# One order for a feed-forward, attention, feed-forward layer: side stages placed between feed-forward steps, and the output product added in the norm's buffer

## The diff under test

The feed-forward passes become unbroken lists `dense`: one for the first pass over double block 0, and one for the six half passes (up, down) that follow; every other step gets a place, counted in dense steps, and `Side.weave` puts it there. The attention units of the second double block are handed out at 1.45 to a step. `WO` adds into the norm's buffer LNX, from which `XS` stores the block to x2d and the next norm's sums read directly. A new step `YC` copies each down-projection tile from PSUM to a buffer Y, on which the spike steps work; the bank is free after the copy. `FIN` is split in two (`FIN`, `RST`), the subtraction of the attention norm is shared by VectorE and GpSimd, the two banks `g` are given out by which came free first, and the values' buffer VA overlaps its columns of ones.

```diff
+class Side:
+    def __init__(self):
+        self.steps = []
+    def add(self, at, *steps):
+        for step in steps:
+            self.steps.append((at, len(self.steps), step))
+    def weave(self, dense):
+        todo = [step for at, _, step in sorted(self.steps)]
+        places = [at for at, _, step in sorted(self.steps)]
+        order = []
+        k = 0
+        for n, steps in enumerate(dense):
+            while k < len(todo) and places[k] <= n:
+                order.append(todo[k])
+                k += 1
+            order += steps
+        return order + todo[k:]
+
+def up_pass(f, sb, lead):
+    blocks = (2 * sb, 2 * sb + 1)
+    fcs = [(blocks[0], fc) for fc in range(lead)] + [(blocks[1], fc) for fc in range(lead)]
+    for g in range(lead // 4, 8):
+        fcs += [(tb, fc) for tb in blocks for fc in range(4 * g, 4 * g + 4)]
+    return [[("UP", f, tb, fc, half)] for tb, fc in fcs for half in (0, 1)]
+
+def down_pass(f, sb):
...
+            if e == 7:
+                steps.append(("YC", f, tb, dc))
...
 def tile_order():
...
+    dense = []
+    first = up_pass(0, 1, 0)
+    first[0] += last
+    dense += first
+    down, last = down_pass(0, 1)
+    dense += down
+    first = up_pass(1, 0, 4)
...
+    side = Side()
+    for sb, rate in ((0, 1.0), (1, 1.45)):
+        base = 256 * sb
+        b = 2 * sb
...
+        side.add(base + 26, ("KV", b))
+        for oc in range(8):
+            side.add(base + 28 + 2 * (oc - oc // 3), ("Q", b, oc, 0), ("Q", b, oc, 1))
...
+        at = base + 76.0
+        for slot in attention_slots(sb):
+            if wo_at and at >= wo_at + 18 and not normed and begins_pair(slot):
+                normed = True
+                for dc in range(DC):
+                    side.add(at + 0.75 * dc, ("CS", 2, b, dc))
+                at += 8.0
...
+            side.add(at, *slot)
+            for step in slot:
+                if step == ("NMV", b, NP - 1):
+                    wo_at = 2 * math.ceil(at / 2) + 6.0
+                    for dc in range(DC):
+                        side.add(wo_at + 2 * dc, ("WO", b, dc), ("XS", b, dc))
+            at += 1 / rate
+        wo_at = 2 * math.ceil(at / 2) + 2.0
+        for dc in range(DC):
+            side.add(wo_at + 2 * dc, ("WO", b + 1, dc), ("XS", b + 1, dc))
+            side.add(wo_at + 2 * dc + 5, ("CS", 2, b + 1, dc))
...
+    return order + side.weave(dense) + last
...
         def free_of(key):
             if kind == "DN":
-                return v_sp, DN_NO[at]
+                return a_y, DN_NO[at]
...
         def vector_program(E):
                 elif kind == "SPK":
-                    y = g_bank(("DN", f, tb, dc))[:]
+                    y = Y[:]
                     if part == 0:
-                        E.wait_ge(t_dn, n)
+                        E.wait_ge(a_y, n)
...
                 elif kind == "WO":
                     _, tb, dc = step
-                    i = SX_NO[("WO", tb, dc)]
                     E.wait_ge(t_wo, WO_NO[(tb, dc)])
-                    E.wait_ge(sx_in[i % NSX], 16 * (i // NSX + 1))
-                    E.tensor_add(sx_t(i), g_bank(("WO", tb, dc))[:], sx_t(i)).then_inc(v_wo, 1)
+                    E.wait_ge(lx_in[dc], 16 * FIN_NO[(2, tb)])
+                    E.tensor_add(lnx_t(dc), g_bank(("WO", tb, dc))[:], lnx_t(dc)).then_inc(v_wo, 1)
...
         def scalar_program(E):
+                elif kind == "YC":
+                    n = DN_NO[step[1:]]
+                    E.wait_ge(t_dn, n)
+                    if n > 1:
+                        E.wait_ge(v_sp, n - 1)
+                    E.activation(Y[:], g_bank(("DN",) + step[1:])[:], AF.Copy).then_inc(a_y, 1)
```

More of the change, by code:

```diff
@@ L52, in attention_slots @@
     scale = []
+    free_from = 0
+    todo = list(range(UNITS_UPTO[2 * sb], UNITS_UPTO[2 * sb + 2]))
     at = 0
-    units = range(UNITS_UPTO[2 * sb], UNITS_UPTO[2 * sb + 2])
-    todo = list(units)
     while todo or waiting or scale:
-        u = todo.pop(0) if todo else None
         at += 1
-        took, done = [], []
+        slot = [("NMV", *pair) for pair, since in scale if at - since >= 2]
+        if slot:
+            free_from = at + 1
+            scale = []
+        if todo and len(waiting) < NPT:
+            waiting.append((todo.pop(0), at))
+            slot.append(("AS", waiting[-1][0]))
@@ L60, in attention_slots @@
         for _ in range(2):
-            if not waiting:
+            if not waiting or scale or waiting[0][1] == at:
                 break
[L63 to L66, removed]
+            u = waiting[0][0]
+            if UNITS[u][2] == 0 and at < free_from:
                 break
             waiting.pop(0)
[L69 to L78, removed]
-    return slots
-def tile_order():
[L84 to L137, removed]
-            if oc >= 2:
[L139 to L307, removed]
-    for g in range(2, 8):
-        for tb in (0, 1):
-            for fc in range(4 * g, 4 * g + 4):
-                up(1, tb, fc)
-    down(1, 0, {})
-    drain_slots()
-    last_spike(1, 0)
-    for dc in range(8):
-        wo_tile(2, dc)
-    load_x(2, 2)
-    stats(2, 2)
-    apply(2, 2)
-    for dc in range(8):
-        wo_tile(3, dc)
-    load_x(2, 3)
-    for fc in range(4):
-        up(1, 2, fc)
-    stats(2, 3)
-    for fc in range(4, 8):
-        up(1, 2, fc)
-        apply(2, 3, range(2 * fc - 8, 2 * fc - 6))
-    for fc in range(8):
-        up(1, 3, fc)
-    for g in range(2, 8):
-        for tb in (2, 3):
-            for fc in range(4 * g, 4 * g + 4):
-                up(1, tb, fc)
-    down(1, 1, {})
-    last_spike(1, 1)
-    return order
@@ new lines, in attention_slots, with begins_pair @@
+            slot.append(("AV", u))
+            if UNITS[u][2] == chunks_of(UNITS[u][0]) - 1:
+                slot.append(("NMA", *UNITS[u][:2]))
+                scale.append((UNITS[u][:2], at))
+        slots.append(slot)
+    return slots
+def begins_pair(slot):
+    return any(step[0] == "AV" and UNITS[step[1]][2] == 0 for step in slot)
+class Side:
[15 more added lines that the diff above has]
+        return order + todo[k:]
@@ new lines, in up_pass @@
+def up_pass(f, sb, lead):
[5 more added lines that the diff above has]
+def down_pass(f, sb):
+    name = "F1" if f == 0 else "F2"
+    tiles = [(2 * sb + i % 2, i // 2) for i in range(16)]
+    dense = []
+    for i, (tb, dc) in enumerate(tiles):
+        for e in range(8):
+            steps = [("DN", f, tb, dc, e)]
+            if i == 0 and e == 0:
+                steps = [("SXL", name, *tiles[0]), ("SXL", name, *tiles[1])] + steps
+            if i > 0 and e in (1, 3, 5):
+                steps.append(("SPK", f, *tiles[i - 1], e // 2))
+                if e == 5:
+                    steps.append(("SXS", name, *tiles[i - 1]))
+            if e == 6 and i + 2 < 16:
+                steps.append(("SXL", name, *tiles[i + 2]))
+            if e == 7:
+                steps.append(("YC", f, tb, dc))
+            dense.append(steps)
+    last = [("SPK", f, *tiles[15], part) for part in range(3)] + [("SXS", name, *tiles[15])]
+    return dense, last
@@ new lines, in tile_order @@
+def tile_order():
+    head = [("LX", 0, 0, dc) for dc in range(DC)]
+    head += [("CS", 0, 0, dc) for dc in range(DC)] + [("FIN", 0, 0), ("RST", 0, 0)]
+    head += [("AP", 0, 0, dc) for dc in range(DC)]
+    head += [("LX", 0, 1, dc) for dc in range(DC)]
+    side = Side()
+    for dc in range(DC):
+        side.add(2 * (dc // 2) + 2, ("CS", 0, 1, dc))
+        side.add(dc // 2 + 12, ("AP", 0, 1, dc))
+        side.add(17, ("LX", 0, 2, dc))
+    side.add(9, ("FIN", 0, 1))
+    side.add(12, ("RST", 0, 1))
+    side.add(100, ("DCAST", "q"), ("DCAST", "o"))
+    for dc in range(DC):
+        side.add(136 + 2 * (dc // 2), ("CS", 0, 2, dc))
+        side.add(147 + 4 * dc, ("AP", 0, 2, dc), ("LX", 0, 3, dc))
+        side.add(180 + 2 * (dc // 2), ("CS", 0, 3, dc))
+        side.add(191 + 4 * dc, ("AP", 0, 3, dc))
+    side.add(143, ("FIN", 0, 2))
+    side.add(146, ("RST", 0, 2))
+    side.add(187, ("FIN", 0, 3))
+    side.add(190, ("RST", 0, 3))
+    down, last = down_pass(0, 0)
+    dense = up_pass(0, 0, 8) + down
+    for dc in range(6):
+        side.add(192 + 8 * dc, ("LX", 1, 0, dc))
+        side.add(240 + 2 * dc, ("CS", 1, 0, dc))
+    order = head + side.weave(dense)
+    dense = []
+    first = up_pass(0, 1, 0)
[4 more added lines that the diff above has]
+    first = up_pass(1, 0, 4)
+    first[0] += last
+    dense += first
+    down, last = down_pass(1, 0)
+    dense += down
+    first = up_pass(1, 1, 12)
+    first[0] += last
+    dense += first
+    down, last = down_pass(1, 1)
+    dense += down
+    side = Side()
+    for sb, rate in ((0, 1.0), (1, 1.45)):
+        base = 256 * sb
+        b = 2 * sb
+        if sb:
+            for dc in range(6):
+                side.add(base - 22 + dc, ("LX", 1, b, dc))
+                side.add(base - 14 + 2 * dc, ("CS", 1, b, dc))
+        side.add(base + 6, ("LX", 1, b, 6), ("LX", 1, b, 7))
```

(145 more changed lines are left out.)

53 lines of the change are left out of this document (24 added, 29 removed).

## The program it belongs to

```python
# x: (8, 2048, 1024) f32; 16 query heads of 64, one key/value head of 64
def ffn(x):
    h = square(relu(x @ W_fc.T))             # 1024 -> 4096
    y = h @ W_proj.T                         # 4096 -> 1024
    mem, count = 0, 0
    for _ in range(5):                       # a leaky spiking neuron on y
        mem = 0.9 * mem + y - (mem > 1)
        count += (mem > 1)
    return count / 5

def attn(x):
    q = (layer_norm(x) * gamma) @ Wq * 64**-0.5
    k, v = split(x @ Wkv)
    return softmax(causal(q @ k.T)) @ v @ Wo

x = x + 0.5 * ffn(layernorm(x))
x = x + attn(layernorm(x))
x = x + 0.5 * ffn(layernorm(x))
```

## The kernel as it stood

| what | before |
|---|---|
| time, median of 3 runs | 1739.15 us (1733.69 to 1755.77) |
| the profiled execution's own time; its span on the slowest core | 1737.29 us; 1735.8 us |
| spans of the 8 cores | 1709.4 to 1735.8 us |
| TensorE busy | 1406.7 us (81%), 6168 matmuls |
| VectorE, ScalarE, GpSimd busy | 620.1, 598.6, 190.7 us |
| mean granted TensorE clock of a core | 0.927 to 0.937 |
| DMA | 176.05 MB, mean 101 GB/s |

### Profiler output for the unedited kernel

The page is one execution under the profiler, slowest core; times in us unless marked ns, Lnnn a source line. Parts: engine busy times, 40 slices in busy tenths (PEclk is TensorE's granted clock), DMA queues, the critical chain, the costliest instruction groups (busy, mean ns, idle before and its releaser), DMA issues.

```text
span 1735.8 us, 20828 instructions; the slowest of 8 cores (1709.4 to 1735.8 us)
## 1 busy us (share of the span) xinstructions
PE 1406.7 (81%) x6168; PEld 553.9 (32%) x6168; DVE 620.1 (36%) x1044; ACT 598.6 (34%) x825; POOL 190.7 (11%) x273
## 2 busy tenths in 40 slices
PE   1599999788788898834677899999999734699998
PEld 0144444333223343311222333333333311244443
DVE  1522477433222244511234322223333403322465
ACT  1233200234667710010134666666666000233100
POOL 0000110331211200002031111101011000100000
PEclk9999999999899999966788999999999867799999
DMA  7388774334022156654312101012212352322442
GB/s 145 121 203 164 122 166 142 112 98 99 25 52 65 25 119 154 204 177 122 129 57 91 49 25 49 25 48 69 92 62 92 109 169 85 103 73 73 125 148 67
DMA packets 55338, 176.05 MB, mean 101 GB/s; under 512 B 6208, under 2 KB 6592, under 8 KB 43584
## 3 DMA queue, kind: packets, MB, share of 16 engines
q1 hardware_dynamic: 51296, 144.99, 26.5%
q0 software_dynamic: 3936, 29.73, 10.8%
HBM read 162.21 MB, written 46.14 MB: 120 GB/s over the span
## 4 chain that ended last, share of the span: by engine, by line
PE 57%; DMA 16%; ACT 8%; DVE 7%; issue 6%; DVEq 3%; SPq 2%; POOL 1%; ACTq 0%; POOLq 0%
PE g L685 21%; PE g L699 18%; DMA SX<-x1d 8%; DMA x1d<-SX 6%; PE sp L778 4%; ACT PT L1035 4%; PE oa L796 4%; PE ob L798 3%; PE g L724 3%; DMA LNX<-xin 2%; DVEq L855 2%; DVE XN L856 1%; DVE SX L955 1%; PE oa L669 1%; ACT RL L1004 1%
## 5 line engine op out<-in xcount | busy, mean ns | idle before, releaser
L685 PE MATMUL g<-XN,WR 128*128 128x512 bf16 x2048 | 510.6, 394 | 41.2 <-DVE XN L856 25.8
L699 PE MATMUL g<-H,WR 128*128 128x512 bf16 x2048 | 469.2, 382 | 17.5 <-DVE SX L890 17.5
L1035 ACT ACTIVATE PT<-sp,NCB 128x1024 bf16<-128x1024 f32 (+1 forms) x320 | 310.8, 985 | 177.7 <-PE sp L780 175.1
L685 PEld LDWEIGHTS g<-XN,WR 128*128 128x128 bf16 x2048 | 187.2, 100 | 297.3 <-issue 117.5
L868 DVE TENSOR_TENSOR H<-RL 128x512 bf16<-128x512 bf16 x256 | 113.0, 442 | 467.3 <-ACT RL L1004 464.2
L699 PEld LDWEIGHTS g<-H,WR 128*128 128x128 bf16 x2048 | 191.8, 98 | 260.7 <-issue 49.1
L1004 ACT ACTIVATE RL<-g 128x512 bf16<-128x512 f32 x224 | 133.2, 596 | 325.2 <-PE g L685 320.1
L969 ACT ACTIVATE XQ<-LNX 128x512 bf16<-128x512 f32 x96 | 56.7, 625 | 334.9 <-DMA LNX<-x1d 118.8
L809 PE MATMUL g<-AO,WR 128*128 128x512 bf16 x256 | 89.8, 515 | 101.5 <-DVE SX L955 87.0
L1163 POOL TENSOR_TENSOR PT<-PT,CST 128x256 bf16<-128x256 bf16 x128 | 85.3, 669 | 524.1 <-ACT PT L1035 524.1
L796 PE MATMUL oa<-PT,VA 128*128 128x512 bf16 (+1 forms) x320 | 113.0, 355 | 36.2 <-ACT PT L1035 22.1
(11 more groups left out here) (73 smaller groups left out, 789.6 us busy)
## 6 DMA issues: line engine op xcount, KB each, us to landing
WR<-fc SPq DMA_DIRECT2D x24, 1024.0 KB, 5.5
WR<-wpj POOLq DMA_DIRECT2D x16, 1024.0 KB, 10.1
WR<-wp SPq DMA_DIRECT2D x16, 1024.0 KB, 5.3
LNX<-xin SPq DMA_DIRECT2D x32, 256.0 KB, 4.2
WR<-wfc POOLq DMA_DIRECT2D x8, 1024.0 KB, 13.4
fc<-WR SPq DMA_DIRECT2D x8, 1024.0 KB, 6.2
SX<-xin SPq DMA_DIRECT2D x32, 256.0 KB, 4.5
x1d<-SX SPq DMA_DIRECT2D x32, 256.0 KB, 6.6
```

The source lines that it names most:

```text
L685: mm = E.matmul(bank[:], w_tile(n, dc * 512 + (fc % 4) * 128), xn_t(tb, dc), start=(dc == 0), stop=(dc == DC - 1))
L699: mm = E.matmul(bank[:], w_tile(n, fc * 128), h_t(tb, fc), start=(fc == 0), stop=(fc == FCN - 1))
L1035: E.activation(p_both(u, o, 512 - o), s_both(u, o), AF.Exp, bias=NCB[:, tb * 8 + pc:tb * 8 + pc + 1]).then_inc(a_ex, 1)
```

## A guess before measuring

TensorE was taken to bound the kernel: first 45 us, then 277, 965 and 216 us of matmuls and 8 us of tail make 1511; about 30 for waits gives 1540 us expected, range 1475 to 1640.

## On the chip

Faster: a run takes 4.6% less time than it did.

| what | before | after |
|---|---|---|
| time, median of 4 runs | 1736.63 us (1733.69 to 1755.77) | 1660.49 us (1656.88 to 1662.12) |
| ratio to before | | 0.9542, 95% interval 0.948 to 0.9605 |
| span of the slowest core | 1735.8 us | 1660.4 us |
| TensorE busy, idle | 1406.7, 329.1 us | 1385.6, 274.8 us |
| mean granted clock of a core | 0.927 to 0.937 | 0.951 to 0.958 |

The account below looks back on a forecast made before the run.

Parts of the forecast that it names:

- the rate of the middle 4144 matmuls: Between the first double block's feed-forward and the end of attention: 0.225 to 0.24 us each, 0.233 as the middle, 965 us.
- TensorE bounds the kernel: Whole kernel: TensorE is busy 1406.7 of 1735.8 us, with 6168 matmuls in either order; how densely they follow varies.
- the lone stretches: 740 to 860 and 1380 to 1450 us, output products and norms alone: 239 matmuls take 190 us, mostly waiting; change removes them.
- The copy on ScalarE: One per down-projection tile, 64 of about 0.6 us, off the path, freeing the bank before the spike chain.
- The first double block: Its feed-forward hardly changes: 1088 matmuls at 0.255 us, giving 277 us.
- The last 920 matmuls: Past the end of attention: about 920 matmuls at 0.235 us, giving 216 us.
- about 30 more for waits: Added to the summed terms: about 30 us for waits that a single fixed order over five engines still holds.
- ScalarE does not take over: At 1.45 attention units a step, exponentials need 1.43 us, while TensorE needs some 2.2 us for 9.8 matmuls.
- The strongest way to the other side: Steps placed by count stall TensorE at norms and pairs' ends; mixed stretches 0.28 us a matmul, 1790 us; slower: chance 0.03.

## Afterwards

### Why the prediction had the direction right and the size wrong

The main cause of the measured 4.6% is a large gain, 106 us from the output product's trips to DRAM, of which an unforeseen loss, 69 us of waits in attention, took back more than half. The step of the forecast that failed is the rate of the middle 4144 matmuls, 0.233 us each, carried over from the old order; 0.268 us was measured. The gain: the output product no longer fetches and stores each tile in DRAM between two products. With only those trips left out of the kernel before (its result then lacks attention), the time fell from 1737 to 1631.6 us, 106 us, with the order of steps untouched. The loss: in the new order an attention unit's value products follow directly behind the next unit's scores, without feed-forward matmuls between. With the value products one slot later and nothing else altered, the changed kernel took 1591.7 us in place of 1660.5, 69 us less; with that direct order put into the kernel before, it took 1812.3 us in place of 1737, 75 us more. Weaving the output products and sums among feed-forward steps added 40 us of gain: with eight of each put at one place the changed kernel took 1700.0 us. Two casts of weights issued together cost 11.5 us. Roughly, -106, +75, -40 and +11.5 make -60 us; -76 was measured. The parts come from kernels of different order, so the sum is a check of size and no proof that they add.

Point by point:

- That TensorE bounds the kernel, and that what varies is how densely its matmuls follow, held. The same 6168 matmuls took 1385.6 us busy in place of 1406.7, at a mean clock of 0.95 in place of 0.93, and 274.8 us idle in place of 329.1.
- That the lone stretches lose most by waiting for the residual that comes by DMA held, and more sharply than it was put: with the trips alone left out, the first 16 output products with all that stood between them took 55.8 us in place of 108.6, at a clock of 0.78 in place of 0.67. What the prediction missed is why three buffers did not hide a load of some 4 us: the load stood behind the previous tile's store in SyncE's queue.
- The copy on ScalarE was put off the path, freeing the bank earlier. Measured: 38.2 us of ScalarE for 64 copies, and 1.8 us of waits at the down products, where they had waited 17.5 us for the spike adds. It held for the bank. It was not off the path everywhere: the copy waits for the spike add before it, and what stands behind it in ScalarE's program waits with it. Once that was the square that TensorE waited 12.6 us for, though the load of the next tile landed no earlier.
- The first double block was to change hardly, 1088 matmuls at 0.255 us, 277 us: 297 us were measured for 1097 (0.271 us). Two casts of weights in DRAM are now issued together, the DMA engines are 0.95 to 0.98 busy from 150 to 250 us, and loads and stores of the residual and the norm come late. With one cast issued later, the same 297 us held 1148 matmuls (0.259 us each) and the kernel took 1649.0 us, 11.5 us less.
- The last 920 matmuls at 0.235 us, 216 us: 212 us for 924.
- The 4144 between were to go at 0.225 to 0.24 us, 965 us, with about 30 more for waits: this is the step that failed. It measured 1106 us for 4134 matmuls, 0.268 us each, 111 us above term and allowance together. With the value products one slot later it is 1033 us, so their place in the order accounts for 73 us of it. 38 us stay, and in that run one wait for a norm tile's cast is 14.9 us long. In the changed kernel, where it is 12.5 us (794 to 806 us), the tile's load stood in SyncE's queue behind a residual load that waited 10.6 us for a store to land. The rest of the 38 is open. The rate had been taken from the old order's mixed stretch and carried over, though the diff shows the slot's steps added at one place. The rate belonged to the order in which scores, feed-forward and value products followed each other, not to the mixture.
- That ScalarE does not take over, reckoned from 1.43 us of exponentials against 2.2 us of matmuls a step, was right as a balance of throughput and beside the point. TensorE waited for single exponentials to end (29.7 us) and for the masks behind them (34.2 us), while ScalarE itself waited 183.9 us for scores.
- The clock had no term of its own; the rate carried over held the 0.99 of the old mixed stretch in it. The middle stretch was granted 0.95.
- The strongest way to the other side, steps placed by count that stall TensorE at each norm and each pair's end, so that the mixed stretches fall to 0.28 us a matmul and the kernel gets slower, had a chance of 0.03. The rate that was measured, 0.268, is nearer to it than to the forecast's 0.233. But the stalls that it named are the smaller part: at a pair's end TensorE waited 21.4 us for the scaling (12.4 before).

What the direct order does is seen in a few microseconds of the changed kernel's trace (start, us, engine, operation, idle before and what ended it):

```profile
1001.77 0.69 ACT L1003 ACTIVATE PT<-sp,NCB 128x512 bf16<-128x512 f32 x1 [0.92 <-PE sp L730]
...
1002.28 0.23 PE L728 MATMUL sp<-QS,KT 64*128 64x128 bf16 x1
...
1002.66 1.35 POOL L1127 TENSOR_TENSOR PT<-PT,CST 128x256 bf16<-128x256 bf16 x2 [0.94 <-ACT PT L1003]
...
1003.48 0.27 PE L746 MATMUL oa<-PT,VA 128*128 128x256 bf16 x1 [0.96 <-POOL PT L1127]
1003.58 0.27 PE L748 MATMUL ob<-PT,VA 128*128 128x256 bf16 x1
1003.71 1.02 PE L639 MATMUL g<-XN,WR 128*128 128x512 bf16 x4
```

A unit's exponential starts at 1001.77, the mask (0.67 us) can begin only when it is done, and the value products that need both stand next on TensorE after 0.23 us of the next unit's scores. TensorE idles 0.96 us, and the four feed-forward matmuls of 1003.71, for which everything was at hand, stand behind them. Before, such a group of four, 0.86 us of work, stood between the scores and the value products in every slot. Counted in the lists of steps, every one of the 320 units had two such groups or more between its own scores and its own values before; in the changed kernel 75 have two, 191 have one and 54 have none. One slot later, 210 have two or more and 110 have one.

### What to carry to other kernels

On an engine that takes its instructions in a fixed order, a rate measured in one order belongs to that order: before it is carried to another, check for each consumer how much ready work lies between it and its producer, and compare that with the producers' whole latency, not their throughput. Here 69 us hung on one more slot of distance, for which the buffers were already there. The same holds for a DMA queue that follows the program's list: a load placed behind a store that waits for a result is not a prefetch, however many slots the ring has. Taking such loads away from the output product was worth 106 us.

### What was not expected of the hardware

- The pauses cost more than their length. The direct order in the kernel before added 46 us of idle time and 28 us of busy time for the same 6168 matmuls, as the mean granted clock fell from about 0.93 to about 0.915, although none of the value products' waits was longer than 2.8 us.
- At full density and a clock of 1.00 the changed kernel's feed-forward matmuls of 512 columns take 150 / 697 = 0.215 us each (1500 to 1650 us). By the Trainium skill ("TensorE: Matmul & The Clock Gate", section "Wait — 56ns, not 53.3ns?") back-to-back matmuls at 2.4 GHz start N / 2.4 GHz + about 2.5 ns apart, which makes 215.8 ns for 512 columns, an estimate; the trace agrees.
- One 2 MB cast from DRAM to DRAM takes 18.5 us when issued away from the first pass and 47.4 us when issued there right behind another, and a 256 KB store issued 8 us after both had landed still took 23.4 us (median of all 32 such stores: 5.0), while the loads held behind it stopped TensorE for 12.6 us.
